# Cross attention: audio values projected per head, and the weighted sums of two heads on the two column halves of TensorE

## What was changed

The value weight of the audio stream, scaled by its gain and split into two fp32r parts, replaces the folded weight. Values are projected for four heads at a time (`v`, 24 jobs per item, in units 2 and 3 of every eight). The sums are taken for two heads at a time, transposed: the stationary operand is 64 value columns, the head of even number writes partitions 0 to 63 of `ps_o` and the odd one 64 to 127. They go in six slices of two key tiles, behind the chunks of units 0 and 1 of every four. `pT` has three slots. The reciprocals of the sums are spread over partitions by a transpose (`rb`) and multiplied in by VectorE; the text output is formed transposed and added to it, and its own transposes (`o`) are gone. The ring of score banks has five banks (four before) and scores run four chunks ahead (three before). The small jobs are placed anew and partly change engine.

```diff
-RING = 4
-HALVES = ((0, AT // 2), (AT // 2, AT))
+RING = 5
+AHEAD = 4
+SLICES = [(2 * i, 2 * i + 2) for i in range(AT // 2)]
+VG = 4
+VW = VG * CD
+VF = AT // 2
...
 def after_scores(n, i):
+    fills = list(SMALL.get((n, i), []))
...
+    if n % 8 in (2, 3):
+        fills.append(("v", (n // 8, CHUNKS * (n % 8 - 2) + i)))
+    if n >= 4 and n % 4 == 1 and i == 1:
+        fills.append(("rb", (n - 4) // 4))
+    return fills
...
+def slot_of(h):
+    return 1 if h % 2 else h // 2 % 2 * 2
...
                     if what == "cp":
-                        for j in range(8):
-                            h = 8 * (arg % 2) + j
-                            mm = nc.tensor.matmul(bank[:, j * CD:(j + 1) * CD], pcT[0:CAT, j // 4, j % 4, :],
-                                                  vcat[0:CAT, h * CD:(h + 1) * CD], start=True, stop=True)
+                        for j in range(2):
+                            for odd in range(2):
+                                h = 2 * (2 * arg + j) + odd
+                                mm = nc.tensor.matmul(bank[CD * odd:CD * odd + CD, j * S:(j + 1) * S],
+                                                      vcat[0:CAT, h * CD:(h + 1) * CD], pcT[0:CAT, j, odd, :],
+                                                      start=True, stop=True)
+                    if what == "v":
+                        g, f = arg
+                        cols = slice(VW * g, VW * g + VW)
+                        for j in range(2):
+                            kt = 2 * f + j
+                            m = min(P, AUD - kt * P)
+                            keys = slice(kt * P, kt * P + m)
+                            for i, (k_part, w_part) in enumerate(((cTh, wvh), (cTh, wvl), (cTl, wvh))):
+                                mm = nc.tensor.matmul(bank[0:m, j * VW:(j + 1) * VW], k_part[:, keys], w_part[:, cols],
+                                                      start=(i == 0), stop=(i == 2))
+                    if what == "rb":
+                        pe.wait_ge(rsum_ready, b * HP + arg + 1)
+                        for t in range(TT):
+                            mm = nc.tensor.transpose(bank[:, t * P:(t + 1) * P], rwide[:, t, :, :].rearrange("p h d -> p (h d)"),
+                                                     ident[:, :])
...
+                def attend(p, part):
+                    if part == 0:
+                        wait_past(pe, o_sb, b * HP + p)
+                        wait_fill(*[FILL_AT[("t", (4 * p + n, i))] for n in range(4) for i in range(CHUNKS)],
+                                  *[FILL_AT[("v", (p // 2, f))] for f in range(VF)])
+                    for kt in range(*SLICES[part]):
                         m = min(P, AUD - kt * P)
-                        mm = nc.tensor.matmul(ps_u[:, 0:S], cx[0:m, kt, :], pT[0:m, h % 2, kt, :],
-                                              start=(kt == 0), stop=(kt == AT - 1), skip_group_check=True)
...
+                        for odd in range(2):
+                            at = VW // 2 * (p % 2) + CD * odd
+                            mm = nc.tensor.matmul(ps_o[CD * odd:CD * odd + CD, 0:S], va[0:m, kt, at:at + CD],
+                                                  pT[0:m, slot_of(2 * p + odd), kt, :],
+                                                  start=(kt == 0), stop=(kt == AT - 1), skip_group_check=True)
+                    if part == len(SLICES) - 1:
+                        mm.then_inc(o_ps, 1)
...
                 for n in range(UNITS):
                     for i in range(CHUNKS):
                         turn(n, i)
-                        if n + 1 < UNITS:
-                            score(n + 1, i)
+                        k = n * CHUNKS + i + AHEAD
+                        if k < UNITS * CHUNKS:
+                            score(k // CHUNKS, k % CHUNKS)
                         for what, arg in after_scores(n, i):
                             use(what, arg)
-                    if n % 2 == 0 and n >= 4:
-                        give(n // 2 - 2)
-                    if n >= 2:
-                        attend(n // 2 - 1, n % 2)
+                        if n >= 4 and n % 4 < 2:
+                            attend(n // 4 - 1, n % 4 * CHUNKS + i)
...
-                def add_head(h):
...
+                def reciprocals(p):
+                    dve.wait_ge(exps, b * UNITS * CHUNKS + (p + 1) * 4 * CHUNKS)
+                    both = rsum[:, 2 * p:2 * p + 2, :].rearrange("p h t -> p (h t)")
+                    own.link(nc.vector.tensor_reduce(both, sums[:, 4 * p:4 * p + 4, :], AX, ALU.add))
+                    own.link(nc.vector.reciprocal(both, both))
+                    nc.vector.tensor_copy(rwide[:, :, :, :], bc(rsum[:, 2 * p:2 * p + 2, :].rearrange("p h t -> p t h"), 3, CD))\
+                        .then_inc(rsum_ready, 1)
+                def normalise_pair(p):
+                    dve.wait_ge(o_ps, b * HP + p + 1)
...
+                        nc.vector.tensor_tensor(oT[:, p, :], ps_o[:, 0:S], rb[:, :], ALU.mult).then_inc(o_sb, 1)
```

More of the change, by code:

```diff
@@ L1708, in by_act @@
         return arg[0] == 1
-    if what == "c":
-        return arg % 2 == 0
-    return what in ("tq", "kt", "vc", "cp", "o")
-def after_scores(n, i):
-    if i == CHUNKS - 1 and n % 2 == 0:
-        return [("q", n // 2 + 1)] if n // 2 + 1 < CH else []
-    return [SMALL[n, i]] if (n, i) in SMALL else []
+    if what == "v":
+        return arg[1] % 2 == 0
+    if what == "tq":
+        return arg >= 2
+    return what in ("kt", "vc", "rb", "c")
+def after_scores(n, i):
+    fills = list(SMALL.get((n, i), []))
+    if i == 0 and n % 2 == 0 and n // 2 + 1 < CH and ("q", n // 2 + 1) not in fills:
+        fills.append(("q", n // 2 + 1))
+    if n % 8 in (2, 3):
[3 more added lines that the diff above has]
+    return fills
 def fills_of():
-    todo = []
+    todo = list(HEAD)
     for n in range(UNITS):
@@ L1746, with cross_fold @@
 FILLS_PER_TURN = len(FILL_LIST)
+def slot_of(h):
+    return 1 if h % 2 else h // 2 % 2 * 2
 def bank_of(i):
     return (i + 1) % 2
-def cross_fold(nc, T, const, wo, fq, fv):
+def cross_fold(nc, T, const, fq, vh, vl, gains):
     ident, ident16, causal16, ones, eps = const
@@ L1758, in cross_fold @@
         c = Scope(nc, stack, "fold")
-        w = {n: c.sb(f"w_{n}", [P, INNER]) for n in ("q", "ka", "va")}
+        w = {n: c.sb(f"w_{n}", [P, INNER]) for n in ("q", "ka")}
         wT = {n: c.sb(f"wT_{n}", [P, HP, P]) for n in w}
+        wv = c.sb("wv", [P, INNER])
+        wv_high = c.sb("wv_high", [P, INNER])
         ps_t = [c.ps(f"ps_t{i}", [P, 4, P]) for i in range(2)]
@@ L1763, in cross_fold @@
         w_in = c.sem("w_in")
+        gains_in = c.sem("gains_in")
+        tanh_done = c.sem("tanh_done")
+        gains_ready = c.sem("gains_ready")
+        split = c.sem("split")
         t_ps = c.sem("t_ps")
@@ L1773, in _ @@
                 sp.dma_start(w[n][:, :], T[f"cross_{n}"]).then_inc(w_in, 16)
-            sp.dma_start(wo[:, :, :], T["cross_o"]).then_inc(w_in, 16)
+            sp.dma_start(gains[:, :], T["gains"]).then_inc(gains_in, 16)
+            sp.dma_start(wv[:, :], T["cross_va"]).then_inc(gains_in, 16)
         @block.tensor
         def _(pe):
-            pe.wait_ge(w_in, 64)
+            pe.wait_ge(w_in, 32)
             for i, (n, g) in enumerate([(n, g) for n in w for g in range(2)]):
@@ L1785, in _ @@
                 mm.then_inc(t_ps, 1)
[L1786 to L1789, removed]
+            pe.wait_ge(t_sb, 4)
+            for i in range(2):
                 for odd in range(2):
-                    rows = slice(CD * odd, CD * odd + CD)
+                    half = slice(CD * odd, CD * odd + CD)
                     for p in range(4):
-                        pair = 4 * (i % 2) + p
-                        mm = nc.tensor.matmul(ps_f[2 * (i % 2) + odd][:, p, :], left[rows, pair, :], right[rows, pair, :],
+                        pair = 4 * i + p
+                        mm = nc.tensor.matmul(ps_f[2 * i + odd][:, p, :], wT["q"][half, pair, :], wT["ka"][half, pair, :],
                                               start=True, stop=True)
@@ L1799, in _ @@
         def _(act):
+            act.wait_ge(gains_in, 32)
+            nc.scalar.activation(gains[:, :], gains[:, :], ACT.Tanh).then_inc(tanh_done, 1)
+            act.wait_ge(tanh_done, 1)
+            nc.scalar.activation(gains[:, :], gains[:, :], ACT.Identity, bias=ones[:, 0:1]).then_inc(gains_ready, 1)
             for i, (n, g) in enumerate([(n, g) for n in w for g in range(2)]):
@@ L1805, in _ @@
         def _(dve):
-            for i in range(8):
-                dst, half, odd = (fq, fv)[i // 4], i // 2 % 2, i % 2
+            dve.wait_ge(gains_ready, 1)
+            nc.vector.tensor_scalar(wv[:, :], wv[:, :], gains[:, 1:2], None, ALU.mult).then_inc(split, 1)
+            dve.wait_ge(split, 1)
+            nc.vector.tensor_scalar(wv_high[:, :].bitcast(U32), wv[:, :].bitcast(U32), HIGH, None, ALU.bitwise_and)\
+                .then_inc(split, 1)
```

(159 more changed lines are left out.)

50 lines of the change are left out of this document (18 added, 32 removed), and 12 rows, old and new, of the table SMALL.

## The program it belongs to

```python
def _L1_xattn_ref(x, context, ...):
    q = _heads(x @ Wq)
    ctx_t, ctx_i, ctx_a = context[:, :77], context[:, 77:93], context[:, 93:]
    sim = (q . k) * SCALE + (q . rel_k[dist]) * SCALE        # text, relative positions
    out = softmax(sim) . v + softmax(sim) . rel_v[dist]
    def stream(W_k, W_v, ctx):
        kh, vh = _heads(ctx @ W_k), _heads(ctx @ W_v)
        a = softmax(einsum('bihd,bjhd->bhij', q, kh) * SCALE)
        return einsum('bhij,bjhd->bihd', a, vh)
    out = out + stream(Wk_ip, Wv_ip, ctx_i) * (tanh(alpha) + 1.0)
    out = out + stream(Wk_ap, Wv_ap, ctx_a) * (tanh(beta) + 1.0)
    return out.reshape(b, nq, INNER) @ Wo + bo
x = _layernorm(x + _L1_xattn_ref(x, ctx, ...))
```

## Baseline

| | |
|---|---|
| median of three runs | 7813.37 us |
| span of the profiled execution | 7804.0 us |
| TensorE busy | 5942.7 us (76%) |
| VectorE busy | 5059.6 us (65%) |
| ScalarE busy | 2721.1 us (35%) |
| GpSimd busy | 906.1 us (12%) |

### Profiler output for the unedited kernel

One profiled execution on the slowest core, in us unless ns is written; L12 is line 12 of the kernel. 1 busy time (PEld: TensorE's weight loads), 2 busy tenths in 40 slices (PEclk: granted clock), 3 DMA queues, 4 the chain that ended last, 5 costly groups with the idle time before them and its releaser, 6 DMA issues. The chain is left out here.

```text
span 7804.0 us, 104376 instructions
## 1 busy us (share of the span) xinstructions
PE 5942.7 (76%) x33834; PEld 4963.4 (64%) x33834; DVE 5059.6 (65%) x8716; ACT 2721.1 (35%) x7154; POOL 906.1 (12%) x500
## 2 busy tenths in 40 slices
PE   4444469986800016999999999999999999998698
PEld 3333358874700015887788778877887788787476
DVE  8999954443598974676667666766676667665312
ACT  3323234441100002444444444444444444443234
POOL 3333310000000750000000000000000000001000
PEclk6555579997955558999999999999999999998799
DMA  0000000003000001000000000000000000000000
GB/s 9 7 6 7 6 15 9 10 13 92 0 0 0 2 13 64 14 18 19 23 12 18 19 23 12 18 19 23 12 18 19 23 12 18 21 16 17 8 11 14
DMA packets 255483, 127.51 MB, mean 16 GB/s; under 512 B 143657, under 2 KB 248001, under 8 KB 252737
## 3 DMA queue, kind: packets, MB, share of 16 engines
q1 hardware_dynamic: 255041, 121.95, 5.7%
HBM read 71.19 MB, written 50.72 MB: 16 GB/s over the span
## 5 line engine op out<-in xcount | busy, mean ns | idle before, releaser
L2094 PE MATMUL cross_ps_u<-cross_pT,cross_cx 128*128 128x256 f32 (+1 forms) x6144 | 1416.3, 380 | 0.5 <-ACT cross_uT L2215 0.5
L2314 DVE COPY cross_pT<-cross_fill 128x512 f32<-128x512 f32 x1024 | 703.8, 687 | 847.4 <-PE cross_fill L2023 801.7
L2094 PEld LDWEIGHTS cross_ps_u<-cross_pT,cross_cx 128*128 128x128 f32 (+1 forms) x6144 | 1139.4, 190 | 146.9 <-ACT cross_uT L2215 0.9
L2337 DVE TENSOR_REDUCE cross_max<-cross_ring 128x1 f32<-128x512 f32 (+1 forms) x1536 | 1035.2, 678 | 257.1 <-PE cross_ring L2009 248.9
L2244 ACT ACTIVATE cross_prob<-cross_ring,cross_negmax 128x512 f32<-128x512 f32 (+1 forms) x1536 | 1024.5, 676 | 468.9 <-DVE cross_negmax L2340 465.7
L2023 PE MATMUL cross_fill<-const_ident,cross_prob 128*128 128x128 f32 (+1 forms) x6144 | 944.9, 276 | 133.7 <-ACT cross_prob L2244 83.2
L2023 PEld LDWEIGHTS cross_fill<-const_ident,cross_prob 128*128 128x128 f32 (+1 forms) x6144 | 734.7, 141 | 369.6 <-issue 122.7
L2009 PE MATMUL cross_ring<-cross_cTh,cross_qh 128*128 128x512 f32 (+1 forms) x1536 | 735.4, 479 | 36.1 <-DVEq L2159 19.6
L1630 PE MATMUL dout_ps<-dout_w,delta_o 128*128 x512 | 61.3, 282 | 791.9 <-DMA dout_w<-in_delta_out_dram 782.2
L2215 ACT ACTIVATE cross_pT<-cross_fill 128x384 f32<-128x384 f32 (+1 forms) x1024 | 336.0, 381 | 905.4 <-PE cross_fill L2023 904.1
L2009 PE MATMUL cross_ring<-cross_cTh,cross_ql 128*128 128x512 f32 (+1 forms) x1536 | 605.3, 394 | 0.0
(11 more groups left out here) (399 smaller groups left out, 10768.6 us busy)
## 6 DMA issues: line engine op xcount, KB each, us to landing
skew_rel_dram<-cross_ext SPq DMA_DIRECT2D x16, 1632.0 KB, 5.3
cross_cs<-in_ctx_dram SPq DMA_DIRECT2D x16, 704.0 KB
cross_rel<-skew_rel_dram SPq DMA_DIRECT2D x16, 616.0 KB, 4.7
skew_prob_dram<-cross_pcat SPq DMA_DIRECT2D x16, 616.0 KB, 5.5
ffn_w<-in_ffn_w_dram SPq DMA_DIRECT2D x32, 256.0 KB, 2.7
experts_w<-in_moe_w_dram SPq DMA_DIRECT2D x16, 256.0 KB, 2.9
dproj_wpad<-in_delta_w_dram SPq DMA_DIRECT2D x1, 3000.0 KB, 10.6
cross_pcat<-skew_prob_dram SPq DMA_DIRECT2D x16, 152.0 KB, 3.5
```

What stands on the lines that cost most here:

```text
L2094: mm = nc.tensor.matmul(ps_u[:, 0:S], cx[0:m, kt, :], pT[0:m, h % 2, kt, :], start=(kt == 0), stop=(kt == AT - 1), skip_group_check=True)
L2314: return nc.vector.tensor_copy(dst, src)
L2337: own.count(nc.vector.tensor_reduce(max3[:, n % 2, i:i + 1], ring[k % RING][:, 0:CHUNK[i]], AX, ALU.max))
```

## A guess before measuring

TensorE was taken to bound the cross stage, busy 3,451 of 3,600 us; -83 - 8 + 60 + 17 + 1.5 = -12 us per item, perhaps 4 more, over sixteen items -255 us: 7,560 us, range 7,340 to 7,870.

## Timing with the edit

The kernel now needs 2.5% more time.

The changed kernel takes 8009.48 us against 7814.76 us for the kernel before beside it: a ratio of 1.0249 (95% interval 1.0235 to 1.0264), 195 us slower.

A forecast was written before the change was run, and what follows sets the result against it.

The forecast's parts named there:

- 16 us of work off an item: Cross stage, TensorE: net saving of 12 us per item from the terms plus perhaps 4 more; sixteen items give -255 us.
- 83 us of old sums: Cross stage, TensorE: 384 recorded matmuls of 256 columns per item, 216 ns each, are removed, saving 83 us.
- 8 us of fold-back product and text transposes: Cross stage, TensorE: the removed fold-back product saves 7 us per item and the removed text transposes 1 us.
- 60 us of new sums: Cross stage, TensorE: 48 slices on overlapping column halves, changes of shape included, add 60 us per item.
- 17 us of value products: Value projection on TensorE: 144 added matmuls of 256 columns at about 0.12 us each, 17 us per item.
- 1.5 us of transposed reciprocals: Cross stage, TensorE: transposes of the reciprocals add 1.5 us per item.
- shorter text products and the deeper ring: Cross stage: shorter text products and the deeper ring of score banks save perhaps 4 us more per item.
- 1.25 was forecast: One slice of eight records on TensorE: 1.1 us in five overlapped steps, plus an estimated 0.15 us change of shape.
- The rival that was named: New sums: column halves run one after the other, 90 us instead of 60, +14 us per item, about 8,040 us; slower 0.20.
- VectorE's mean load (175 us per item): Cross stage: VectorE loses about 16 us of accumulation, gains as much in value copies, and stays below TensorE.
- units without sums would run at VectorE's pace: Cross stage, units holding no sums: they now run at VectorE's pace; no size was given.

## Looking back

### Why the prediction was wrong

The forecast was 7,560 us, 3% faster; the kernel became 195 us slower.

**TensorE's work: right in sum, in part by luck.** The prediction took 16 us of work off an item: 83 us of old sums and 8 us of fold-back product and text transposes go; 60 us of new sums, if the two column halves overlap, 17 us of value products and 1.5 us of transposed reciprocals come; shorter text products and the deeper ring give perhaps 4, an amount without a row behind it (the text products alone gave 3). The halves do overlap, and better than that: eight records take 1.01 us instead of 1.73 (1.25 was forecast), so the sums cost 48 us. By this alone the work would have fallen by 28 us. It fell by 14, from 248 to 234: counted in the traces from start to start, idle time left out, the value products take 20 us, and the scores and the transposes of weights, which the change leaves as they are, 122 us against 112. The sum had no term for that. Part of it is the granted clock, 0.97 instead of 0.99: with both of the waits below taken off and the clock at 0.99 they take 118 us. The rival that was named, halves one after the other, did not happen; the slowdown came from elsewhere.

**VectorE and ScalarE: the step that failed.** The prediction compared VectorE's mean load (175 us per item) with TensorE's, found it lower, and took all of TensorE's saving as time saved. It named that units without sums would run at VectorE's pace, and gave that no price. ScalarE, busy 43% of the time, does not appear in it. The error is one of order, not of load: the old sums, 2.6 us behind a unit's third chunk, 3.46 us with the query and the fold-back product at every second one, were TensorE's work at the very moment when the other two engines needed time. In the changed kernel a slice of 1.0 us, a value job of 0.7 us or nothing stands there, and the idle time of TensorE rose from 11.5 to 38.9 us per item. Two chains come out from under the old sums:

- *ScalarE's order at the border of units (211 us).* It copies the third transposed chunk (0.66 us), in two of eight units also a bank of values, and only then takes the next unit's first exponential, for which TensorE's next transposition waits. TensorE waited 141 us for it in 2,500 us (52 before, all at the first three units of an item, directly before which no old sum stands). With that exponential taken ahead of the copy the kernel took 7798.7 us instead of 8009.5 and the wait was 28 us.
- *VectorE's long text steps (230 us).* At the ends of units 13 to 23 VectorE adds and reduces the text scores, 1.4 to 2.7 us a piece, and empties no bank meanwhile. Before, the sums ran beside them. With these steps cut to two columns (part of the text and image attention left out) the kernel took 7779.8 us instead of 8009.5.

The second chain is seen at units 13 and 14. VectorE in the changed kernel, then TensorE:

```profile
4506.40 1.43 DVE L2414 TENSOR_TENSOR cross_sti<-cross_sti,cross_rel 128x1232 f32<-128x1232 f32 x1
4507.75 1.44 DVE L2415 TENSOR_TENSOR cross_sti<-cross_sti,cross_near 128x1232 f32<-128x1232 f32 x1
4509.40 0.69 DVE L2366 COPY cross_pT<-cross_fill 128x512 f32<-128x512 f32 x1 [0.21 <-DVE cross_sti L2415]
```

```profile
4507.90 0.59 PE L2066 MATMUL cross_fill<-cross_xT,cross_fq 128*128 128x256 f32 x2
4510.22 0.65 PE L2058 MATMUL cross_fill<-const_ident,cross_prob 128*128 128x128 f32 x4 [1.73 <-DVE cross_pT L2366]
```

In the kernel before, the sums stand beside the same two additions, and the transposes behind them wait for nothing:

```profile
4438.03 1.44 DVE L2359 TENSOR_TENSOR cross_sti<-cross_sti,cross_rel 128x1232 f32<-128x1232 f32 x1
4439.39 1.43 DVE L2360 TENSOR_TENSOR cross_sti<-cross_sti,cross_near 128x1232 f32<-128x1232 f32 x1
```

```profile
4436.93 2.75 PE L2094 MATMUL cross_ps_u<-cross_pT,cross_cx 128*128 128x256 f32 x12
4439.52 0.60 PE L2023 MATMUL cross_fill<-const_ident,cross_prob 128*128 128x128 f32 x4
```

**Main cause.** The change took from TensorE the work that hid ScalarE's copy and exponential and VectorE's text steps at the ends of units, and put it where it hides neither: TensorE saved 14 us of work per item and waits 27 us more. Either chain alone costs the changed kernel more than the 195 us lost. With both taken off, the kernel took 7578.5 us, 18 us above the forecast, and an item 245.6 us where the sum of the prediction gives 259.4 - 16 = 243.4. That this is so near is in part chance: an item has 18 us of idle time, not the 11.5 of the kernel before, and 227.5 us of work where the sum gives 232.

A mere shortage of work in the units without sums is not the cause: with the sums spread over all units the kernel took 8080.2 us. Nor is the cutting of the sums: with three slices together it took 7991.3 us.

Neither edit was run on the kernel before, so the 211 and 230 us are what the two chains cost the changed kernel, and not what the change added to each. By the traces the wait for the exponential grew by 10 us per item (5.4 to 15.4) and the waits for VectorE's copies and query jobs by 10 (2.8 to 12.6), together 20 of the 27 us of added idle time; the rest are smaller waits that no run took off.

### What to carry to other kernels

When an in-order engine's work shrinks or moves, ask what ran beside it: take each wait of that engine for another, list what the other does from its release to the answer, and see whether the work that stays between is as long. A mean load of 67% or 43% on the other engines says nothing of that. Where a chain comes bare, the order on the helper engine (the exponential that the next step waits for ahead of a copy that nobody waits for yet) can be worth more than the place of the work.

### What the hardware showed unexpectedly

- Two fp32 products with 64 stationary columns on opposite halves of the array overlapped almost fully: 126 ns per record instead of 216, change of shape included. Over the 385 slices in 2,500 us the two records of a pair start 7 ns apart (median), and the next pair starts 0.21 us later. The Trainium skill (TensorEngine Tiling (Array Packing), Key Properties) says that different tiles can load weights and multiply in parallel; the trace agrees with 1.01 us for eight records.
- The waits behind VectorE's text steps cost twice. After the wait of 1.73 us in unit 14 (TensorE busy 2.49 of 4 us) the granted clock was 0.70 and then 0.50, which is the lower level, 1.2 GHz, in the next two stretches of 4 us, and a row of four transposes took 0.76 us from start to start instead of 0.41. With the text steps cut the clock of the stage was 0.99 instead of 0.97, and 5 us of the 15 us gained per item were TensorE's work, which took less time at that clock. The waits for the exponential, up to 1.5 us each, did not show this: with the exponential taken ahead, idle time fell by 13 us per item and the clock stayed at 0.97. Stretches of 4 us of the changed kernel:

```profile
4506.00:4510.00 4.00, 2.49 (x17) 1.50 (x13) 3.79 (x4) 1.73 (x6) 0.00 (x0) 1.00 0.00 0
4510.00:4514.00 4.00, 3.46 (x14) 2.44 (x14) 3.06 (x8) 0.91 (x3) 0.00 (x0) 0.70 0.01 2
4514.00:4518.00 4.00, 3.79 (x14) 3.07 (x14) 2.65 (x5) 1.73 (x6) 0.00 (x0) 0.50 0.00 0
```
